# Four-layer graph network: last layer's second power taken after the weights, fp32 state product in five turns

### What does this kernel compute?

```python
def reference(x, adj, ...):                       # x 32 x 256 x 128, adj 256 x 256, fp32
    h = relu(layernorm(x)); x = x + L0(h, adj)    # relu([h, A'h, (2A'^2 - I)h] @ Theta + bias)
    h = relu(layernorm(x)); x = x + L1(h, adj)    # 5 gated steps
    h = relu(layernorm(x)); x = x + L2(h, adj)    # attention
    h = relu(layernorm(x)); x = x + L3(h, adj)
    return x
# L1, one step (both matrices are adj):
#   m = adj @ h ; u3 = h @ u3_w.T
#   z = sigmoid(m @ w3.T + u3 + b) ; r = sigmoid(m @ w4.T + u3 + b)
#   h = (1 - z) * h + z * tanh(m @ w5.T + (r * h) @ u5_w.T + b)
# L3, adj0 = adj1 = adj, so the weights of equal powers are summed (cheb3):
#   y = h W0 + adj h W1 + adj^2 h W2 + adj^3 h W3
```

### What was edited?

Layer 3 is computed as y = P + adj^2 Q with P = h W0 + adj h W1 and Q = h W2 + adj h W3. The hop is adj alone (256 columns), Q is formed by the weights, split into hi and lo, and multiplied by adj^2 for two graphs at a time (`PAIR`), into the bank that holds P. adj^3 (`power2`) is gone. Results are 128 rows of two graphs. In five late turns of layer 1 (0.4, 1.4, 2.4, 3.3, 3.4) the state is not split, and its product with U3 is one fp32 matmul. All four lists of turns are laid anew, those of the layers before included.

```diff
-LAST = 3
+PAIR = 2
...
 TENSOR = """
...
-    adj_low:3.4 turn2:2@3 row:1@4 u3:3.4@6 w4:3.4 w4_low:3.4 column:2@0 w5:3.4@5 w34:3.4 u5:3.4 var:2@1 hop3:0@2
-    back_kept:3@4 turn3:0@6 back:3@7 row:2@0 hop3_low:0 hop3_c:0@4 attend_t0:1@7 attend_t1:1 out3:0.0@3 turn2:3@1
-    out3_hops:0 column:3@2 out3_c:0.0 row:3@5 var:3@0 attend_t0:2@7 attend_t1:2 turn3:1@4 hop3:1@0 hop3_low:1
-    hop3_c:1@1 out3:1.0@2 out3_hops:1 out3_c:1.0 turn3:2@1 attend_t0:3@0 attend_t1:3 hop3:2@3 hop3_low:2 hop3_c:2@0
-    out3:2.0@5 out3_hops:2 out3_c:2.0 hop3:3@4 turn3:3@6 hop3_low:3 hop3_c:3@0 out3:3.0@7 out3:3.1@2 out3_hops:3
-    out3_c:3.1 out3_c:3.0
...
+    turn2:2@3 w4:3.4 w4_low:3.4 row:1@7 w5:3.4@0 w34:3.4 u5:3.4 column:2@7 back_kept:3@4 back:3@6 var:2@3 turn3:0@7
+    row:2@6 attend_t0:1@1 attend_t1:1 q:0@5 turn2:3@2 hop3:0@6 hop3_low:0 column:3@3 p:0.0@6 row:3@0 var:3@2
+    q_hops:0 attend_t0:2@7 attend_t1:2 turn3:1@4 p:0.1@3 hop3:1@1 hop3_low:1 q:1@2 q_hops:1 p:1.1 p:1.0
+    attend_t0:3@4 hop_q:0.1 attend_t1:3 hop3:2@0 turn3:2@7 hop3_low:2 hop_q:0.0 q:2@2 q_hops:2 p:2.0@4 p:2.1@1
+    hop_q_low:0.1 turn3:3@0 hop3:3@5 hop3_low:3 q:3@7 hop_q_low:0.0 q_hops:3 p:3.1 p:3.0 hop_q:1.0 hop_q_low:1.0
+    hop_q:1.1 hop_q_low:1.1
...
+def node_rows(c, r):
+    return x3_all[:, c * PAIR:(c + 1) * PAIR, r * P:(r + 1) * P]
...
+def q_low(g, k):
+    dve.wait_ge(q_hi_set, at("q_hi", g))
+    low_of(q_of(q_lo, g), bank("q", g)[:, 0:N].rearrange("p (t o) -> p t o", t=NT), q_of(q_hi, g), q_lo_set)
...
-act.activation(hops3[g], bank("hop3", g), ACT.Copy).then_inc(hops3_set, 1)
-def hop_c_step(g, k):
-    act.wait_ge(hop3_c_sum, at("hop3_c", g))
-    act.activation(hop_c[g], bank("hop3_c", g)[:, 0:N], ACT.Copy).then_inc(hop_c_set, 1)
+act.activation(hops3[g], bank("hop3", g)[:, 0:N], ACT.Copy).then_inc(hops3_set, 1)
+def q_high(g, k):
+    act.wait_ge(q_sum, at("q_hops", g))
+    act.activation(q_of(q_hi, g), bank("q", g)[:, 0:N].rearrange("p (t o) -> p t o", t=NT), ACT.Copy).then_inc(q_hi_set, 1)
...
-def power2(g, k):
-    node_product(out, adj2_hi, adj_tr_hi, True)
-    node_product(out, adj2_hi, adj_tr_lo, False)
-    node_product(out, adj2_lo, adj_tr_hi, False).then_inc(power_sum[2], 1)
...
 def u3(g, k):
-    pe.wait_ge(state_lo_set, at("state_lo", g, k))
-    gate(out, U3, state_hi[g], state_lo[g], True)
+    if ("state_lo", g, k) in count:
+        pe.wait_ge(state_lo_set, at("state_lo", g, k))
+        gate(out, U3, state_hi[g], state_lo[g], True)
+    else:
+        pe.wait_ge(gate_half_set, 1)
+        state_ready(pe, g, k)
+        pe.matmul(out, gate_half[:], state[g], start=True, stop=False, skip_group_check=True)
...
 def hop3(g, k):
-    hop_high(out, h3_hi[g], both_tr_hi, both_tr_lo, True)
+    hop_high(out[:, 0:N], h3_hi[g], adj_tr_hi, adj_tr_lo, True)
...
+def q_own(g, k):
+    by_weight(out, h3_turned[g], cheb3[:, 2, :], True)
+def q_hops(g, k):
+    pe.wait_ge(hops3_set, at("hops3", g))
+    by_weight(bank("q", g), hops3[g], cheb3[:, 3, :], False).then_inc(q_sum, 1)
+def p_rows(g, r):
+    first = g - g % PAIR
+    out = take("p", g, r, result_set, at("result", g // PAIR, r)) if g == first else bank("p", first, r)
+    pe.matmul(tiles(out, g - first), tiles(h3_turned[g], r), cheb3[:, 0, :], start=g == first, ...)
+    pe.wait_ge(hops3_set, at("hops3", g))
+    pe.matmul(tiles(out, g - first), tiles(hops3[g], r), cheb3[:, 1, :], start=False, ...)
+def hop_q(c, r):
+    out = bank("p", c * PAIR, r)[:, 0:PAIR * D]
+    for g in range(c * PAIR, (c + 1) * PAIR):
+        pe.wait_ge(q_hi_set, at("q_hi", g))
+    for t in range(NT):
+        for left in (adj2_tr_hi, adj2_tr_lo):
+            pe.matmul(out, left[:, t, r * P:(r + 1) * P], q_hi[c][:, t], start=False, ...)
+def hop_q_low(c, r):
+    for t in range(NT):
+        last = pe.matmul(out, adj2_tr_hi[:, t, r * P:(r + 1) * P], q_lo[c][:, t], start=False, ...)
+    last.then_inc(out3_sum, 1)
```

More of the change, by code:

```diff
@@ L48 @@
 VECTOR = """
[L49 to L68, removed]
+    stats0:0 adj_lo adj_t_lo:0.0 adj_t_lo:0.1 norm0:0 stats0:1 power0_lo:0.0 h0_lo:0 power0_lo:0.1 norm0:1 stats0:2
@@ new lines @@
+    h0_lo:1 stats0:3 bias_lo norm0:2 x1:0 stats1:0 h0_lo:2 norm0:3 norm1:0 x1:1 h0_lo:3 stats1:1 ht_lo:0.0 power1_lo
+    gate_lo m_lo:0.0 norm1:1 x1:2 stats1:2 rh:0.0 norm1:2 ht_lo:1.0 kept:0.0 lift:0.0 state:0.0 ht_lo:2.0 m_lo:1.0
+    ht_lo:0.1 rh:1.0 m_lo:2.0 m_lo:0.1 rh:0.1 kept:1.0 lift:1.0 state:1.0 kept:0.1 lift:0.1 state:0.1 rh:2.0 x1:3
+    ht_lo:1.1 ht_lo:0.2 kept:2.0 lift:2.0 stats1:3 state:2.0 m_lo:1.1 m_lo:0.2 ht_lo:2.1 norm1:3 rh:0.2 rh:1.1
+    kept:0.2 m_lo:2.1 lift:0.2 ht_lo:3.0 state:0.2 rh:2.1 kept:1.1 lift:1.1 m_lo:3.0 ht_lo:0.3 state:1.1 m_lo:0.3
@@ new lines @@
+    ht_lo:1.2 kept:2.1 rh:0.3 lift:2.1 state:2.1 rh:3.0 lift:0.3 m_lo:1.2 kept:0.3 state:0.3 ht_lo:2.2 kept:3.0
+    lift:3.0 rh:1.2 m_lo:2.2 state:3.0 ht_lo:0.4 ht_lo:3.1 rh:2.2 m_lo:0.4 lift:1.2 kept:1.2 state:1.2 kept:2.2
+    lift:2.2 rh:0.4 state:2.2 m_lo:3.1 ht_lo:1.3 kept:0.4 lift:0.4 state:0.4 ht_lo:2.3 rh:3.1 x2:0 m_lo:1.3 stats2:0
+    kept:3.1 m_lo:2.3 var_eps2:0 lift:3.1 rh:1.3 state:3.1 rh:2.3 kept:1.3 lift:1.3 state:1.3 ht_lo:3.2 lift:2.3
+    ht_lo:1.4 kept:2.3 m_lo:3.2 state:2.3 spread:0 square:0 m_lo:1.4 rh:3.2 variance:0 shift:0 ht_lo:2.4 kept:3.2
@@ new lines @@
+    lift:3.2 state:3.2 rh:1.4 scores_t0:0 m_lo:2.4 scores_t1:0 kept:1.4 ht_lo:3.3 lift:1.4 peak:0 state:1.4 rh:2.4
+    m_lo:3.3 nbias:0 x2:1 stats2:1 kept:2.4 var_eps2:1 lift:2.4 state:2.4 rh:3.3 inv_t0:0 x2:2 values_t0:0 kept:3.3
+    stats2:2 lift:3.3 state:3.3 inv_t1:0 var_eps2:2 values_t1:0 spread:1 ht_lo:3.4 square:1 x3:0 stats3:0 m_lo:3.4
+    variance:1 shift:1 rh:3.4 var_eps3:0 scores_t0:1 scores_t1:1 kept:3.4 peak:1 lift:3.4 nbias:1 spread:2 x1_kept:3
+    square:2 x2:3 inv_t0:1 variance:2 stats2:3 values_t0:1 inv_t1:1 var_eps2:3 shift:2 values_t1:1 h3_lo:0
@@ L69 @@
+    norm2_dve:3 scores_t1:2 x3:1 scores_t0:2 stats3:1 peak:2 var_eps3:1 nbias:2 spread:3 square:3 inv_t0:2
+    values_t0:2 variance:3 inv_t1:2 values_t1:2 shift:3 h3_lo:1 scores_t0:3 x3:2 peak_t0:3 nbias_t0:3 stats3:2
+    scores_t1:3 var_eps3:2 peak_t1:3 nbias_t1:3 inv_t0:3 values_t0:3 norm3_dve:2 inv_t1:3 values_t1:3 h3_lo:2 q_lo:1
+    q_lo:0 x3:3 stats3:3 var_eps3:3 norm3_dve:3 h3_lo:3 result:0.1 q_lo:2 result:0.0 q_lo:3 result:1.0 result:1.1
 """
 SCALAR = """
-    adj_hi adj_t_hi:0.0 adj_t_hi:0.1 h0_hi:0 power0_hi:0.1 power0_hi:0.0 bias_hi h0_hi:1 h0_turned:0 hops0_b hops0_a
@@ L72 @@
[L72 to L76, removed]
@@ new lines @@
+    r_gate:1.4 raised_t1:0 m_hi:2.4 z_gate:1.4 ht_hi:3.3 cand:1.4 leaky_t0:0 r_gate:2.4 m_hi:3.3 leaky_t1:0
+    z_gate:2.4 cand:2.4 minus_mean2:1 r_gate:3.3 weights_t0:0 z_gate:3.3 weights_t1:0 cand:3.3 h2:1 minus_mean2:2
+    ht_hi:3.4 tanh:0 m_hi:3.4 h2:2 r_gate:3.4 raised_t0:1 raised_t1:1 z_gate:3.4 cand:3.4 leaky_t1:1 minus_mean3:0
+    leaky_t0:1 weights_t0:1 weights_t1:1 h3_hi:0 h3_turned:0 raised_t0:2 raised_t1:2 tanh:1 leaky_t1:2 h2:3
+    leaky_t0:2 hops3:0 minus_mean3:1 weights_t0:2 weights_t1:2 q_hi:0 h3_hi:1 raised_t0:3 tanh:2 raised_t1:3
@@ L95 @@
[L95 to L109, removed]
@@ new lines @@
+    adj:2.0@7 turn:0.1@5 w4:1.0 adj_low:2.0 w5:1.0@1 w4_low:1.0 adj:0.1@3 adj_low:0.1 u3:0.1@4 w34:1.0 u5:1.0 w4:0.1
+    w4_low:0.1 w5:0.1@5 u3:2.0@3 w4:2.0 w34:0.1 u5:0.1 w4_low:2.0 out0_hops:3 turn:1.1@4 w34:2.0 w5:2.0@0 turn:0.2@5
+    u5:2.0 adj:1.1@7 adj:0.2@6 adj_low:1.1 adj_low:0.2 u3:1.1@0 u3:0.2@2 w4:1.1 turn:2.1@3 w4:0.2 w4_low:1.1
+    w4_low:0.2 w5:0.2@5 adj:2.1@7 adj_low:2.1 w34:1.1 w34:0.2 w5:1.1@1 u5:0.2 u5:1.1 u3:2.1@2 w4:2.1 w4_low:2.1
+    turn1:3@6 adj:3.0@7 adj_low:3.0 turn:0.3@1 w5:2.1@3 w34:2.1 u5:2.1 adj:0.3@6 adj_low:0.3 turn:1.2@5 u3:3.0@7
@@ new lines @@
+    u3:0.3@2 w4:0.3 w4:3.0 w4_low:0.3 w5:0.3@0 w4_low:3.0 u3:1.2@3 w34:0.3 adj:1.2@4 u5:0.3 adj_low:1.2 w34:3.0
+    turn:2.2@5 w5:3.0@1 u5:3.0 w4:1.2 w4_low:1.2 w5:1.2@2 adj:2.2@0 adj_low:2.2 w34:1.2 u3:2.2@1 u3:0.4@6 turn:0.4@5
+    u5:1.2 turn:3.1@7 w4:2.2 w4_low:2.2 adj:0.4@4 adj_low:0.4 w5:2.2@5 w34:2.2 u5:2.2 w4:0.4 adj:3.1@4 w4_low:0.4
+    u3:3.1@5 w5:0.4@7 adj_low:3.1 w34:0.4 turn:1.3@0 u5:0.4 w4:3.1 turn:2.3@2 adj:1.3@4 w4_low:3.1 adj_low:1.3
+    w5:3.1@1 adj:2.3@6 back:0@0 adj_low:2.3 w34:3.1 u3:1.3@2 u5:3.1 w4:1.3 w4_low:1.3 u3:2.3@3 w4:2.3 w5:1.3@4
@@ new lines @@
+    w4_low:2.3 w34:1.3 u5:1.3 w34:2.3 turn:3.2@7 w5:2.3@2 turn2:0@5 u5:2.3 adj:3.2@6 turn:1.4@5 column:0@1
+    adj_low:3.2 u3:3.2@3 adj:1.4@4 adj_low:1.4 w4:3.2 w4_low:3.2 w5:3.2@6 turn:2.4@0 row:0@5 var:0@1 w34:3.2 u5:3.2
+    u3:1.4@2 w4:1.4 w4_low:1.4 w5:1.4@1 adj:2.4@3 adj_low:2.4 w34:1.4 turn:3.3@7 u5:1.4 u3:2.4@4 w4:2.4 w4_low:2.4
+    adj:3.3@6 adj_low:3.3 w5:2.4@0 w34:2.4 back:1@1 u5:2.4 u3:3.3@2 w4:3.3 w4_low:3.3 w5:3.3@7 w34:3.3 back:2@1
+    u5:3.3 turn2:1@6 attend_t0:0@4 column:1@0 turn:3.4@5 attend_t1:0 adj:3.4@2 adj_low:3.4 u3:3.4@1 var:1@5
@@ L125 @@
```

(57 more changed lines are left out.)

97 lines of the change are left out of this document (45 added, 52 removed).

### What does the profiler show before the change?

How to read it: one execution, slowest core, us unless ns; L and a number is a source line. 1 busy time by engine, 2 the same in 40 slices (tenths; PEclk the granted TensorE clock), 3 DMA queues, 4 the chain that set the end, 5 groups by cost and what they waited for, 6 DMA issues and landing times.

```text
span 112.0 us, 2534 instructions; the slowest of 8 cores (110.7 to 112.0 us)
## 1 busy us (share of the span) xinstructions
PE 105.8 (94%) x796; PEld 99.7 (89%) x796; DVE 88.7 (79%) x263; ACT 78.4 (70%) x214; POOL 49.4 (44%) x89
## 2 busy tenths in 40 slices
...
GB/s 91 76 263 302 124 6 0 0 0 0 3 9 0 3 0 0 0 6 0 0 0 0 6 3 0 0 0 6 3 0 0 0 6 3 47 0 47 0 53 47
DMA packets 2505, 3.09 MB, mean 28 GB/s; under 512 B 539, under 2 KB 1980, under 8 KB 2492
## 3 DMA queue, kind: packets, MB, share of 16 engines
...
...
...
## 4 chain that ended last, share of the span: by engine, by line
PE 74%; issue 9%; POOL 7%; DVE 7%; ACT 1%; POOLq 0%
PE psum L810 14%; PE psum L828 8%; PE psum L833 8%; PE psum L829 8%; PE psum L817 7%; PE psum L1005 7%; PE psum L803 7%; PE psum L1092 6%; PE psum L823 4%; POOL rstd L364 3%; PE psum L1059 2%; DVE y L458 1%; PE psum L843 1%; PE psum L1035 1%; DVE ht_lo L409 1%
## 5 line engine op out<-in xcount | busy, mean ns | idle before, releaser
L383 POOL TENSOR_TENSOR state_lo<-state,state_hi 128x256 fp32r<-128x256 f32 x20 | 15.5, 775 | 27.7 <-ACT state_hi L693 27.7
L828 PE MATMUL psum<-m_hi,gate_hi 128*128 128x256 f32 x60 | 19.7, 329 | 0.0
L364 POOL TENSOR_TENSOR rstd<-var_eps,minus_half 128x2 f32<-128x2 f32 x16 | 12.3, 770 | 13.2 <-DVE var_eps L451 12.5
L833 PE MATMUL psum<-m_lo,gate_hi 128*128 128x256 f32 x60 | 17.1, 285 | 0.0
L829 PE MATMUL psum<-m_hi,gate_lo 128*128 128x256 f32 x60 | 16.8, 280 | 0.0
L706 ACT ACTIVATE r_gate<-psum,gate_b 128x256 f32<-128x256 f32 x20 | 9.5, 473 | 4.0 <-PE psum L833 3.7
L1005 PE MATMUL psum<-rh,gate_u 128*128 128x256 f32 x40 | 12.1, 383 | 0.0
L828 PEld LDWEIGHTS psum<-m_hi,gate_hi 128*128 128x128 f32 x60 | 11.3, 189 | 0.5
L829 PEld LDWEIGHTS psum<-m_hi,gate_lo 128*128 128x128 f32 x60 | 11.4, 189 | 0.3
L833 PEld LDWEIGHTS psum<-m_lo,gate_hi 128*128 128x128 f32 x60 | 11.3, 188 | 0.1
L810 PE MATMUL psum<-both_tr_hi,ht_hi 128*128 128x256 f32 x40 | 11.3, 306 | 0.0
...
## 6 DMA issues: line engine op xcount, KB each, us to landing
...
```

Source lines behind the costliest of these rows:

```text
L364: pool.tensor_tensor(rstd[layer][g], var_eps[layer][g], minus_half[:], ALU.pow).then_inc(rstd_set[layer], 1)
L383: pool.tensor_tensor(state_lo[g], state[g], state_hi[g].bitcast(F32), ALU.subtract).then_inc(state_lo_set, 1)
L828: pe.matmul(out, gate_hi[:, which, :], v_hi, start=start, stop=False, skip_group_check=True)
L833: return pe.matmul(out, gate_hi[:, which, :], v_lo, start=False, stop=False, skip_group_check=True)
```

### How long did it take before?

| | before |
|---|---|
| median of 3 runs (lowest, highest) | 113.45 us (113.39, 113.50) |
| profiled execution: time, span of its slowest core | 113.75 us, 112.0 us |
| spans of the 8 cores | 110.7 to 112.0 us |
| TensorE matmul busy | 105.8 us (94%), 796 instructions |
| VectorE busy | 88.7 us (79%), 263 |
| ScalarE busy | 78.4 us (70%), 214 |
| GpSimd busy | 49.4 us (44%), 89 |
| granted TensorE clock, slowest core | 1.00 of full |

### Faster or slower?

New time over old: 1.0251, so slower.

| | before | after |
|---|---|---|
| median (lowest, highest) | 113.47 us (113.39, 114.83), 4 runs | 116.69 us (116.27, 116.92), 4 runs |
| ratio, 95% interval | | 1.0251 (1.0169 to 1.0333): slower |
| profiled execution: time, slowest core's span | 113.75 us, 112.0 us | 116.62 us, 114.8 us |
| TensorE matmul records | 796 | 779 |

What follows compares the result with a forecast made beforehand. TensorE was taken to bound the kernel. Gains of 1.0 us ahead of graph 3's turn, 0.5 from its earlier turn and 0.5 in attention, less 0.2 tail and 0.1 stores, gave 1.7 us: 111.7 us, range 110.5 to 113.2.

Steps and rivals of the forecast that it cites:

- TensorE bounds the kernel, so of its 3.8 us less the 1.0 us ahead of graph 3's last turn into the attention reaches the end: TensorE, all waits from 92 us on: 3.8 us less work, of which 1.0 us net ahead of 92.32 shortens the kernel.
- Half a microsecond from graph 3's turn coming earlier: Ahead of graph 3's turn: about 0.5 us gained since graph 0's hop3 no longer stands before its back-turn.
- Half a microsecond in the attention chain, from less work on ScalarE and GpSimd: Graph 3's attention, 92.32 to 104.8 us: 0.5 us gained as ScalarE and GpSimd lose state splits and wide copies.
- The order of all four lists laid anew costs nothing in the sum: All lists of turns: the sum held no term for the new order.
- the ways to slower: Relay at the end idles TensorE at its copies, new order costs a microsecond of waits: 114.0 us; slower had 0.11.
- A tail of 4.1 us in place of 3.9: Behind graph 3's operand: relay of hop, copy, weights, copy, second hop takes about 4.1 us, against 3.9 us of products.
- Last stores 0.1 us more: At the end of the kernel: last stores of 128 KB instead of 64 KB cost 0.1 us.
- The slack of graph 3 is 0.5 us, so work taken out behind its turn only opens holes: Graph 3's last operand at 104.8, hop at 105.26: slack only 0.5 us, so filler removed behind 92.32 mostly opens holes.

### Why was the prediction wrong?

It forecast 111.7 us, 1.7 faster; the kernel took 116.69, 3.2 slower (ratio of the means 1.0251).

The main cause of the measured loss is the new order of the turns, not the new arithmetic. The same arithmetic in the old order took 114.4 us, 2.3 us less than the changed kernel. In the profiled execution of the changed kernel three cores were hardly hurt by the order: their spans were 111.6 to 111.8 us, and the median core of the old order with the same arithmetic had 111.45. The slowest core had 114.8, and the slowest core is the time. Against core 0 (111.7) it lost in three places:

- 0.9 us to the granted clock of TensorE, which fell from 2.4 to 1.2 GHz at 90.7 us: from the last candidate product to the last product it took 23.6 us against 22.7. The clock fell on 20 of 32 cores. With five products on zeros put into the waits ahead of that point it fell on none, and the time went from 116.69 to 115.65 (0.8 us by the ratios).
- 1.5 us up to the end of layer 1, where two operations of VectorE took 1.00 and 1.15 us beside GpSimd and the fastest core had 0.42 and 0.62. With the weight sums on GpSimd, which the change had moved beside the second, put back early, that one took 0.41 us and the time went from 116.69 to 116.04; the first stayed long on seven of eight cores.
- 0.8 us in the last store: 3.1 us from the last addition to the end, against 2.3 to 2.4 on the other seven cores and 2.3 on all eight before. No run took this away, and its cause is open.

With the zero products and the early weight sums together the time was 115.17. The 0.8 us from there to 114.4 lie ahead of the last candidate product, which started at 86.7 us in the median of the cores against 85.9. I put them down to the first collision, which stayed on four of eight cores, and to waits of the new order; no run took these away singly.

Point by point:

- *TensorE bounds the kernel, so of its 3.8 us less the 1.0 us ahead of graph 3's last turn into the attention reaches the end.* This is the step that failed first. With the third power (1.4 us of TensorE) left out in the old order, layer 1 became 0.15 us shorter, and TensorE waited 0.67 us for a gate at that spot. TensorE was 94% busy, but its sum of work did not set the time of that stretch.
- *Half a microsecond from graph 3's turn coming earlier.* None: from the last candidate product to the turn of the third normalized state of graph 3 it was 5.5 us before and after, with 2.1 us of graph 0's hop gone from it. In the old order, moving graph 0's narrowed hop from ahead of this turn to behind it left the turn at 5.3 us and made the kernel 1.1 us slower (114.99 against 113.92): the 0.7 us of products cost 0.8 us behind the turn.
- *Half a microsecond in the attention chain, from less work on ScalarE and GpSimd.* None: 12.0 us before, 12.2 after. That TensorE's sum of work does not set this stretch either shows in the old order with the new last layer: some 1.4 us less of it behind the turn (an estimate from the lengths of its rows), and 12.95 us to graph 3's last hop in place of 12.69. Where in TensorE's list a product stands does matter there, as the moved hop shows.
- *The order of all four lists laid anew costs nothing in the sum.* It is the second step that failed, and the larger one: 2.3 us. It stood only among the ways to slower, as one microsecond of waits and 114.0 us; the clock, the collisions and the uneven cores were not in it. What is left, some 0.5 us, the same arithmetic in the old order already took more than the kernel before (ratio 1.0048).
- *A tail of 4.1 us in place of 3.9.* Right in kind, and small: from the last hop's start to the last product's end 4.35 and then 4.43 us. *Last stores 0.1 us more*: none on seven cores, 0.8 on the slowest.
- *The slack of graph 3 is 0.5 us, so work taken out behind its turn only opens holes.* Right in sense, and it should have been asked of the stretch ahead of that turn too. The 0.5 compared a mark of the chain of waits (105.26) with one of the timeline; by the timeline alone the hop starts at 105.01, 0.2 us behind its operand. The holes, places where TensorE waits, were taken to be free, and in the changed kernel they went with the fall of the clock.

On the clock: on the slowest core the trace lists no wait of TensorE over 0.31 us between 80 and 90.6 us, and its clock is 1.00 up to 90 us and 0.50 from 91 to 94. The Trainium skill, TensorE: Matmul & The Clock Gate, section "What's actually happening", says that the gate follows how busy the engine has recently been. The effect of the zero products agrees (from 20 of 32 cores to none). The busy share of one stretch does not sort the cores, though: between 88 and 91 us TensorE was busy for 2.60 of 3 us on the core that lost the clock and for 2.36 on core 0, which kept it. Which of the new order's features takes it is open. The same hole in the old order kept the clock on 32 of 32 cores, with the fp32 products added it fell on 2 of 32, and the changed kernel without the fp32 products lost it on 8 of 32. The kernel before lost it too, on 5 cores (0.984 or 0.985) in three of 32 further runs. So the new order makes the fall frequent and is not needed for it, and none of the features tried is by itself behind it.

On the collisions: the Trainium skill, SBUF — State Buffer, section "SBUF: two separate sides", says that a VectorE operation with two SBUF inputs and a GpSimd operation that reads SBUF hold their shared ports exclusively, and that the first to start has them for its whole instruction. The trace agrees in that one of the pair is long each time: VectorE 1.00 us beside GpSimd's 0.74, or VectorE 0.42 and GpSimd 1.02. Which one it is cannot be read from the starts as recorded: GpSimd's is the earlier one on all eight cores of the changed kernel, by 1 to 6 ns on the five where GpSimd is long and by 8 to 11 ns on the three where VectorE is.
